# Six pairs of a conditional product flipped at the end of the first stage instead of every eighth

**Trace summary.** How to read it: one execution, slowest core, us unless ns; L and a number is a source line. 1 busy time by engine, 2 the same in 40 slices (tenths; PEclk the granted TensorE clock), 3 DMA queues, 4 the chain that set the end, 5 groups by cost and what they waited for, 6 DMA issues and landing times.

```text
span 350.2 us, 5446 instructions
## 1 busy us (share of the span) xinstructions
PE 342.1 (98%) x2043; PEld 213.2 (61%) x2043; DVE 268.7 (77%) x288; ACT 136.7 (39%) x128; POOL 42.9 (12%) x156
## 2 busy tenths in 40 slices
PE   8999998999999999999999999999999999999996
PEld 7898896979899944444444444444444444444443
DVE  0667999677877767878787868787787878787876
ACT  1555655445555351343343142233232322332330
POOL 3232322157722100000000000000000000000000
PEclk9999999999999999999999999999999999999999
DMA  7999999999998135999999999999999999999634
GB/s 256 416 409 408 413 416 419 415 421 416 418 416 347 62 120 190 357 322 313 324 321 350 336 389 417 411 417 410 411 417 240 369 415 346 396 413 365 260 154 180
DMA packets 39770, 121.45 MB, mean 347 GB/s; under 512 B 10049, under 2 KB 10306, under 8 KB 39746
## 3 DMA queue, kind: packets, MB, share of 16 engines
q1 hardware_dynamic: 33408, 119.55, 88.8%
q10 hardware_dynamic: 6338, 1.57, 3.4%
HBM read 78.64 MB, written 40.89 MB: 341 GB/s over the span
## 4 chain that ended last, share of the span: by engine, by line
PE 91%; DMA 6%; DVE 1%; issue 1%; ACT 0%; SPq 0%; POOL 0%; POOLq 0%; ACTq 0%; DVEq 0%
PE ps_o L428 63%; PE ps_y L406 25%; DMA slots<-in_x 6%; PE ps_y L398 1%; PE ps_o L406 1%; DVE y_max L543 0%; PE ps_o L383 0%; ACT slots L483 0%; PE ps_y L464 0%; PE ps_o L464 0%; SPq L251 0%; POOL x_q L342 0%; DVE all_max L531 0%; DVE slots L597 0%; PE ps_o L377 0%
## 5 line engine op out<-in xcount | busy, mean ns | idle before, releaser
L428 PE MATMUL ps_o<-w_qt,x_q 128*128 128x512 f16 x904 | 196.4, 379 | 0.3 <-DVE x_q L605 0.3
L428 PEld LDWEIGHTS ps_o<-w_qt,x_q 128*128 128x128 f16 x904 | 88.4, 98 | 107.1 <-PE ps_o L383 0.7
L488 ACT ACTIVATE x_q<-slots,scal 128x1024 int16<-128x1024 f32 x54 | 62.1, 1149 | 139.9 <-PE ps_o L428 139.9
L597 DVE SCALAR_TENSOR_TENSOR slots<-ps_o,scal,slots 128x1024 f32<-128x1024 f32 (+1 forms) x65 | 82.1, 1263 | 41.3 <-PE ps_o L428 40.9
L406 PEld LDWEIGHTS ps_y<-w_sel,slots 128*128 128x128 f32 x912 | 103.6, 193 | 8.4 <-issue 4.3
L406 PE MATMUL ps_y<-w_sel,slots 128*128 128x128 f32 x912 | 105.8, 277 | 2.4 <-DMA slots<-in_x 1.7
L543 DVE TENSOR_REDUCE y_max<-slots 128x1 f32<-128x1024 f32 x61 | 73.7, 1219 | 31.2 <-ACT slots L483 30.9
L483 ACT ACTIVATE slots<-ps_y 128x1024 f32<-128x1024 f32 x61 | 62.5, 1024 | 53.4 <-PE ps_y L406 51.1
L590 DVE TENSOR_TENSOR slots<-slots 128x1024 f32<-128x1024 f32 x64 | 77.8, 1217 | 0.5 <-DMA slots<-in_x 0.5
L342 POOL COPY w_sel<-slots 64x64 f32 x116 | 27.2, 235 | 57.9 <-PE ps_y L406 46.4
L583 DVE TENSOR_SCALAR x_q<-x_q 128x1024 f16<-128x1024 int16 x56 | 23.5, 419 | 1.8 <-ACT x_q L488 1.8
(11 more groups left out here) (39 smaller groups left out, 35.3 us busy)
## 6 DMA issues: line engine op xcount, KB each, us to landing
slots<-in_x SPq DMA_DIRECT2D x118, 512.0 KB, 9.8
out<-slots SPq DMA_DIRECT2D x63, 512.0 KB, 7.9
y_dram<-slots SPq DMA_DIRECT2D x14, 512.0 KB, 11.5
slots<-y_dram SPq DMA_DIRECT2D x14, 512.0 KB, 10.7
slots<-in_ffn_wt SPq DMA_DIRECT2D x8, 512.0 KB, 10.6
slots<-in_x_half SPq DMA_DIRECT2D x6, 512.0 KB, 10.8
slots<-in_x SPq DMA_DIRECT2D x4, 256.0 KB, 4.0
slots<-in_cond_w SPq DMA_DIRECT2D x1, 512.0 KB, 3.2
```

Source lines behind the costliest of these rows:

```text
L428: return pe.matmul(ps_o[:, buf, half_out], weights[:, c * P:(c + 1) * P].bitcast(F16), w_qt[:, c, half_out], start=(c == 0), stop=(c == TC ...
L488: act.activation(x_q_of(n), y, ACT.Copy, scale=scal[:, 1:2]).then_inc(s_round, 1)
L597: dve.scalar_tensor_tensor(xn, product, scal[:, 2:3], xn, ALU.mult, ALU.add).then_inc(s_fin, 1)
```

**Timings so far.**

- median of 3 runs: 351.51 us (351.24 to 351.57)
- the profiled execution's own time: 351.92 us
- its span: 350.2 us
- PE busy: 342.1 us (98%)
- DVE busy: 268.7 us (77%)
- ACT busy: 136.7 us (39%)
- DMA, HBM read and written: 78.64 MB and 40.89 MB, mean 341 GB/s
- granted TensorE clock: 1.0 throughout

**Task.**

```python
W = weights[condition]                         # (128, 64, 64), one of 16 tables for each b
y = jnp.einsum('bct,bcd->bdt', x, W)           # x: (128, 64, 1024) float32
input_scale  = max(max|y| / 448, 1e-12)
weight_scale = max(max|weight| / 448, 1e-12)   # weight: (1024, 1024)
y_q = round(clip(y / input_scale, -448, 448))
w_q = round(clip(weight / weight_scale, -448, 448))
out = x + einsum('bsi,oi->bso', y_q, w_q) * (input_scale * weight_scale) + bias
```

**Patch.** Pairs 55, 58, 59, 60, 61 and 62 are flipped in place of 4, 12, ..., 44. Pairs 56, 57 and 63 stay in PSUM in place of 61, 62 and 63; y of 56 and 57 is reduced by VectorE out of PSUM, and all four PSUM buffers are now one tensor. The flipped pairs have five places for their weights (before one), and W of pair 63 is selected ahead of those of 56 to 62. The 14 spills and the eight loads of weight chunks follow other tables. GpSimd waits for the weight's scale later. VectorE reduces y of pair 62 out of PSUM ahead of ScalarE's copy, and the first filling products at the end of the stage wait for that copy. In the second stage the clipped, flipped y goes to the upper half of its own place.

```diff
-    IN_PSUM = (PAIRS - 3, PAIRS - 2, PAIRS - 1)
-    spilled = [13 + 8 * k // 3 for k in range(14)]
-    flipped = list(range(4, 48, 8))
-    kept = [p for p in range(PLACED) if p not in spilled and p not in flipped]
+    IN_PSUM = (LAST, LAST + 1, PAIRS - 1)
+    spilled = [5, 12, 19, 26, 28, 29, 30, 33, 35, 38, 41, 42, 45, 47]
+    flipped = [PLACED] + list(range(LAST + 2, PAIRS - 1))
+    copied = [p for p in range(PAIRS) if p not in IN_PSUM]
+    kept = [p for p in copied if p not in spilled and p not in flipped]
+    LAST_SEL = 52
+    FLIP_W = 5
+    selected = list(range(PLACED + 1)) + [PAIRS - 1] + list(range(PLACED + 1, PAIRS - 1))
+    W_AT_PAIR = (2, 5, 8, 9, 15, 17, 20, 22)
-    W_SCALE_AT = 34
+    W_SCALE_AT = 33
-    order = [PAIRS - 3, PAIRS - 2, PLACED, PAIRS - 1] + list(range(PLACED + 1, PAIRS - len(IN_PSUM))) + kept + spilled
+    order = [IN_PSUM[0], IN_PSUM[1], kept[0], IN_PSUM[2]] + kept[1:] + spilled
...
-        ps_y = ctx.enter_context(nc.psum_tensor("ps_y", [P, 2, T], F32))
-        ps_o = ctx.enter_context(nc.psum_tensor("ps_o", [P, 2, O], F32))
+        ps = ctx.enter_context(nc.psum_tensor("ps", [P, 4, T], F32))
+            return ps[:, 2 + IN_PSUM.index(p) if p in IN_PSUM[:2] else p % 2, :]
+        def product_at(n):
+            return ps[:, 2 * (n % 2), :]
...
-                if p % 3 == 0 and p // 3 < TC:
-                    c = p // 3
+                if p in W_AT_PAIR:
+                    c = W_AT_PAIR.index(p)
                     sp.dma_start(w_raw(c), ffn_wt[c * P:(c + 1) * P, :]).then_inc(s_wload[c], 16)
...
+                        if chunks[0] == 0 and q == 1:
+                            pool.wait_ge(s_scal, 1)
                         round_w(chunks[q // 2])
...
+            for p in selected[LAST_SEL:]:
+                idx = indices(p // 2)
...
+                take(p, idx)
...
             def y_of(p):
-                pe.wait_ge(s_sel, p + 1)
-                if p not in IN_PSUM:
-                    pe.wait_ge(s_ycopy, p + 1)
-                elif p > IN_PSUM[0]:
-                    pe.wait_ge(s_ycopy, 2 + IN_PSUM[0])
+                pe.wait_ge(s_sel, selected.index(p) + 1)
+                if p in copied or p == PAIRS - 1:
+                    pe.wait_ge(s_ycopy, copies(p - 1) + 1)
+                elif p == IN_PSUM[0]:
+                    pe.wait_ge(s_scal, 1)
...
             y_of(PAIRS - 1)
+            pe.wait_ge(s_ycopy, 2 + len(copied))
+            pe.wait_ge(s_yred, 2 + PAIRS - 1)
             keep_busy(5)
             spread_max(1)
...
-                act.wait_ge(s_y, RING + p + 1)
-                act.activation(slots[:, slot, :], ps_y[:, p % 2, :], ACT.Copy).then_inc(s_ycopy, 1)
+                if p == copied[-1]:
+                    act.wait_ge(s_yred, 2 + p + 1)
+                else:
+                    act.wait_ge(s_y, RING + p + 1)
+                act.activation(slots[:, slot, :], y_at(p), ACT.Copy).then_inc(s_ycopy, 1)
...
-            for p in range(IN_PSUM[0]):
-                dve.wait_ge(s_ycopy, 2 + p + 1)
-                reduce_y(p, slots[:, y_slot(p), :])
+            for p in range(PAIRS - 1):
+                if p in copied[:-1]:
+                    dve.wait_ge(s_ycopy, 2 + copies(p))
+                    reduce_y(p, slots[:, y_slot(p), :])
+                else:
+                    dve.wait_ge(s_y, RING + p + 1)
+                    reduce_y(p, y_at(p))
...
-                    dve.tensor_scalar(x_q_ahead.bitcast(F16), x_q_ahead, -Q_MAX, Q_MAX, ALU.max, ALU.min
+                    dve.tensor_scalar(staged(flip_steps.index(n + FLIP_ROUND)), x_q_ahead, -Q_MAX, Q_MAX, ALU.max, ALU.min
                                       ).then_inc(s_flclip, 1)
```

More of the change, by code:

```diff
@@ L48, in adaln_ffn_kernel, with copies @@
     PLACED = LAST - 1
-    IN_PSUM = (PAIRS - 3, PAIRS - 2, PAIRS - 1)
-    spilled = [13 + 8 * k // 3 for k in range(14)]
-    flipped = list(range(4, 48, 8))
-    kept = [p for p in range(PLACED) if p not in spilled and p not in flipped]
-    N_SPILL = len(spilled)
-    assert len(kept) + len(flipped) == SLOTS - RING and not set(spilled) & set(flipped)
+    IN_PSUM = (LAST, LAST + 1, PAIRS - 1)
[3 more added lines that the diff above has]
+    kept = [p for p in copied if p not in spilled and p not in flipped]
+    N_SPILL = len(spilled)
+    assert len(kept) + len(flipped) == SLOTS - 2 and not set(spilled) & set(flipped)
+    def copies(p):
+        return sum(k <= p for k in copied)
+    LAST_SEL = 52
+    FLIP_W = 5
+    selected = list(range(PLACED + 1)) + [PAIRS - 1] + list(range(PLACED + 1, PAIRS - 1))
     W_AT = SLOTS - TC
-    W_SCALE_AT = 34
+    W_AT_PAIR = (2, 5, 8, 9, 15, 17, 20, 22)
+    W_SCALE_AT = 33
     W_GROUP = 9
@@ L178, in adaln_ffn_kernel, with staged @@
         x_q_ahead = w_sel[:, :, :].rearrange("p q d -> p (q d)").bitcast(I16)
-        w_pair = consts[:, 3 * P:4 * P]
+        w_pair = consts[:, 3 * P:(3 + FLIP_W) * P].rearrange("p (k d) -> p k d", k=FLIP_W)
         def x_q_of(n):
             return x_q_ahead if n == AHEAD else x_q[:, in_x_q.index(n) % 2, :]
+        def staged(k):
+            return slots[:, y_slot2(flip_steps[k]), BANK:].bitcast(F16)
         def turned(k):
@@ L194, in w_int @@
             return w_qt[:, c, :].bitcast(I16)
-        ps_y = ctx.enter_context(nc.psum_tensor("ps_y", [P, 2, T], F32))
-        ps_o = ctx.enter_context(nc.psum_tensor("ps_o", [P, 2, O], F32))
-        last_quarter = ps_y[:, 0, 0:BANK // 2]
-        max_rows = ps_o[:, 0, 0:P]
-        unread = ps_o[:, 0, BANK:]
+        ps = ctx.enter_context(nc.psum_tensor("ps", [P, 4, T], F32))
+        last_quarter = ps[:, 3, 0:BANK // 2]
+        max_rows = [ps[:, buf, 0:P] for buf in (2, 0)]
+        unread = [ps[:, buf, BANK:] for buf in (2, 0)]
         def y_at(p):
-            return ps_o[:, 1, :] if p == IN_PSUM[0] else ps_y[:, p % 2, :]
+            return ps[:, 2 + IN_PSUM.index(p) if p in IN_PSUM[:2] else p % 2, :]
+        def product_at(n):
+            return ps[:, 2 * (n % 2), :]
         s_cond = sem("cond_ready")
@@ L257, in spill @@
             def spill(p):
-                sp.wait_ge(s_ycopy, 2 + p + 1)
+                sp.wait_ge(s_ycopy, 2 + copies(p))
                 j = spilled.index(p)
@@ L323, in _, with place_w, indices, take @@
                                pattern=[[-1, P]], channel_multiplier=1).then_inc(s_const, 1)
-            def select(group, first=False, flip=False, chunks=()):
+            def place_w(p, h):
+                cols = slice(h * D, (h + 1) * D)
+                if p in flipped:
+                    return slice(0, P), w_pair[:, flipped.index(p) % FLIP_W, cols]
+                rows = slice(h * C, (h + 1) * C)
+                return rows, w_sel[rows, p % SELS, cols]
+            def indices(pairs):
+                _, idx = nc.values_load_multi_w_load_instructions(
+                    cond_in[0:1, bass.ds(pairs * 4, 4)], engines=[mybir.EngineType.Pool], min_val=0, max_val=NCOND - 1,
+                    skip_runtime_bounds_check_because="cond_in is clamped to the table's range")
+                return idx
+            def take(p, idx):
+                for h in range(2):
+                    rows, place = place_w(p, h)
+                    last = pool.tensor_copy(place, w_all[rows, bass.ds(idx[2 * (p % 2) + h], 1), :]
+                                            .rearrange("p a d -> p (a d)"))
+                last.then_inc(s_sel, 1)
+            def select(group, first=False, chunks=()):
                 for q in range(SELS):
                     if q % 2 == 0:
[L330 to L333, removed]
+                        idx = indices(group * (SELS // 2) + q // 2)
                     if first and q == 0:
@@ L336, in select @@
                     pool.wait_ge(s_y, group * SELS + (RING - SELS + q + 1))
[L337 to L344, removed]
+                    take(q, idx)
                     if chunks and q % 2 == 1:
                         pool.wait_ge(s_sel, group * SELS + q + 1)
+                        if chunks[0] == 0 and q == 1:
+                            pool.wait_ge(s_scal, 1)
                         round_w(chunks[q // 2])
@@ L356, in _ @@
             select(0, first=True)
-            with pool.Fori(0, (W_GROUP - 1) // 2) as two:
-                select(two * 2 + 1, flip=True)
-                select(two * 2 + 2)
+            with pool.Fori(1, W_GROUP) as group:
+                select(group)
             pool.sem_inc(s_wint, 1)
-            pool.wait_ge(s_scal, 1)
             for k in range(TC // 2):
[L363 to L366, removed]
+                select(W_GROUP + k, chunks=(2 * k, 2 * k + 1))
+            for p in selected[LAST_SEL:]:
+                idx = indices(p // 2)
+                done = selected.index(p)
+                if (p in flipped) != (selected[done - 1] in flipped):
+                    pool.wait_ge(s_sel, done)
+                if p in flipped:
+                    k = flipped.index(p)
+                    if k >= FLIP_W:
```

(40 more changed lines are left out.)

**Effect.**

| | before | changed |
|---|---|---|
| median of 6 runs | 351.44 us (351.20 to 352.08) | 348.24 us (347.91 to 348.48) |
| the profiled execution's own time | 351.92 us | 347.91 us |
| its span | 350.2 us | 346.2 us |
| PE busy | 342.1 us | 339.3 us |
| DMA, all that was moved, mean | 347 GB/s | 351 GB/s |

The account below looks back on a forecast made before the run. First stage bound by TensorE for most of its length, by DMA in its middle; second stage by TensorE. Gains of at most 1.4 us and 0.9 us, less 0.6 us, give 1.7 us: 349.8 us, range 348.6 to 351.5.

Parts of the forecast that it names:

- The early flips only brought TensorE sooner to a wait for x: First stage, 40 to 60 us: DMA share 1.03, TensorE idle 1.1 us, chain over a load of 14.30 us.
- The second stage stays as long as it was: Second stage: TensorE without a gap for 219.45 us; nothing in its order or buffers makes it longer.
- A flip is worth 0.64 us to TensorE: First stage: plain pair 1.80 us, flipped 1.02 us plus switching; a flip saves 0.64 us only where TensorE binds.
- 0.14 us of switching: First stage, TensorE: about 0.14 us of switching on entry to a flipped pair, counted against its saving.
- Gaps of 0.6 us that the loads would still leave: First stage: 0.6 us taken off the gain of at most 2.3 us, as the DMA engines have no slack.
- 96.6 us without an idle gap: Pair 4 to end of pair 57: 53 plain pairs and one flip, ending at 110.8 us; at most 1.4 us gained.
- 10.9 us from pair 57 to the spreading of the maximum: End of first stage: spreading 10.9 us after pair 57, before 11.8 us; 0.9 us more gain.
- the pace was set too slow, at 1.27 us: Pairs 58 to 62: copies of 1.02 us and reductions of 1.22 us; VectorE paces them at about 1.27 us.
- The last pairs do not get all that TensorE saves: Last six pairs: not the full 5 x 0.64 us, since VectorE paces, then copy of 62 and fillers stand in line.

**Why the prediction was right in its direction and too small in its size.**

The main cause of the 3.2 us is the move of the six flips, from places where TensorE soon waits for data to places where it does not. With all flips taken out, the old kernel took 351.96 us in place of 351.54 us and the changed one 351.29 us in place of 348.24 us: the six flips were worth 0.4 us (0 to 0.6 us) where they stood and are worth 3.05 us where they stand now. Not all of the 2.6 us between is the place's alone, since the changed kernel without flips also stands 0.98 us for the copy of pair 62, which the old one did not have in line. The sum is more direct the other way round: with the old tables of spills and weight chunks put back, the changed kernel took 348.85 us, so the tables are worth 0.6 us of the 3.2 us, and the move, with the end of the stage arranged for it and the later wait for the weight's scale, the other 2.6 us. The later wait, made alone in the old kernel, left it at 351.51 us. What it is worth beside the move no run shows; the old kernel without flips stood 0.29 us at that wait.

- **The early flips only brought TensorE sooner to a wait for x.** Right. Without them TensorE worked through 31 plain pairs and still started pair 31 no later (62.77 us in place of 63.30 us, in both 52.6 us behind the copy of pair 1), since the DMA engines, not TensorE, set when its x was there.
- **The second stage stays as long as it was.** Right: 219.45 us of products without a gap, before and after.
- **A flip is worth 0.64 us to TensorE.** Wrong in size, though the forecast did not hang on it. Where every eighth pair was flipped it was 0.4 us: from one flip to the next took 13.90 us in place of 14.3 us for eight plain pairs. The prediction counted 0.14 us of switching; that stands behind the flip, and the seven plain pairs that follow take 0.2 us more as well. Flips in a row pay this once, which is a second reason why they are worth more at the end.
- **Gaps of 0.6 us that the loads would still leave.** This is the first step that failed. The prediction gave the stretch from pair 4 to pair 57 as 96.6 us without an idle gap, 1.4 us shorter than before, and then took 0.6 us off because the DMA engines had no slack. In the changed kernel this stretch ran from 13.6 us, where pair 3 ended, to 109.89 us, which is 96.3 us, 1.6 us shorter than before: nothing was left to take off. The DMA share (the mean busy share of the DMA engines) is 1.03 as before, but TensorE is busy 20.00 of 20 us both from 20 to 40 and from 40 to 60 us. The DMA engines having no slack did not mean that x comes late: the order of the transfers was changed as well, and with the old tables one load, ahead of pair 31, came late again, and the kernel took 0.6 us more.
- **10.9 us from pair 57 to the spreading of the maximum** (the product that brings the maximum over all y to every row, from which the scale is made; pairs 58 to 63 and all that follows up to there are the tail)**.** This is the second step that failed, again only in size: it measured 10.2 us, so the tail gave 1.6 us in place of 0.9 us. The mechanism was right: VectorE paces the flipped pairs (with half of four reductions left out the spreading came 9.4 us behind pair 57 and the time was 347.55 us), and ScalarE's copy of pair 62 and the five filling products stand in line behind it (without the fillers it came 9.55 us behind pair 57). But the pace was set too slow, at 1.27 us. The rows that were read show VectorE's reductions alone, 1.22 us each with idle time between them, and the pace was put a little above that. In a row without waits they follow each other every 1.13 us (four from 112.14 to 116.65 us), 0.7 us less over five. The trace of before has one such pair, 1.14 us apart:

```profile
118.66 1.22 DVE L543 TENSOR_REDUCE y_max<-slots 128x1 f32<-128x1024 f32 x1 [0.57 <-ACT slots L483]
119.80 1.21 DVE L543 TENSOR_REDUCE y_max<-ps_o 128x1 f32<-128x1024 f32 x1
```

- **The last pairs do not get all that TensorE saves.** Right. From the start of pair 55 to the end of pair 63 TensorE took 12.65 us (104.87 to 117.52 us) in place of 9 x 1.79 = 16.1 us for plain pairs, which is 3.5 us less, 0.6 us of waits for ScalarE's copies included. Then it stood 1.45 us behind VectorE and the copy of pair 62, in place of 0.98 us without flips. That leaves 3.0 us, and 3.05 us is measured. The Trainium skill bears on it in "TensorEngine Tiling (Array Packing)", section "PSUM Bottleneck": tiling the array speeds up TensorE but not the evacuation of PSUM. The trace agrees: two flipped pairs take TensorE 1.95 us and their two copies 1.94 us, while two reductions take 2.3 us.

With no deduction (0.6 us), the tail at its measured length (0.7 us), and 0.2 us more in the stretch from pair 4 to pair 57, the forecast gain of 1.7 us becomes 3.2 us. The forecast of 349.8 us had its lower bound at 348.6 us; the time came out at 348.24 us.

**What to carry to other kernels.**

Work saved on an engine counts only behind the last point at which that engine waits for somebody else; ahead of a wait for data it buys next to nothing (here 0.4 us of about 2.5 us), so move a scarce saving to the stretch where its engine binds, and see who paces the rest of the pipeline there. A kernel with the saving taken out altogether, before and after the move, is a cheap way to weigh the place: 0.4 us against 3.05 us here. It has to be read with what else the move brought along, here a copy of 0.98 us in line that only the changed kernel has. When estimating a stretch in which an engine will run without waits, take its pace from instructions that follow each other, not from the duration of one that stands alone.

**What the runs showed of the hardware.**

Two instructions of VectorE or ScalarE overlap at their ends: single reductions are recorded with 1.22 us and four in a row with 4.59 us, single copies with 1.02 us and two with 1.94 us.

Going back from a flipped pair to plain ones cost TensorE 0.14 us of standing and some 0.2 us in the pairs behind (12.74 us for seven, in place of 12.5 us).

Without the five filling products TensorE stood idle for 1.92 us, after a stretch of flipped pairs with short waits between them. The granted clock then fell to 0.50, which is 1.2 GHz of 2.4 GHz, for the first products of the second stage; the chain's second-stage piece took 220.61 us in place of 219.45 us, although the idle time was only 0.5 us longer than the 1.45 us that the changed kernel has at the same place with its clock at 1.0. It did not happen in each execution: two of six runs kept the clock at 1.0. The Trainium skill, "TensorE: Matmul & The Clock Gate", section "What's actually happening", has it that half the rate is the default and that activity releases it; the trace agrees with the two levels, and shows that fillers which lie on the critical path can still pay for themselves: the four runs at the lower clock took 348.87 to 349.02 us, and the changed kernel with its fillers 347.91 to 348.48 us.
